# Layer norm, linear attention and an FP4 feed-forward on 8 cores: loads and turns reordered at the start and the change of phase, VectorE's grid passes interleaved, block scales made by GpSimd

## What was changed

The units of the first two groups are put in another order (16 of q first, then k and v); the norms of later groups are placed by tables made for it. GpSimd makes the scale of a phase 1 job (times 1/6, at least 1e-12), VectorE only the reciprocal. Between the two grid passes of a half stand the next job's maximum (half 0) or a unit's result (half 1). At the start GpSimd has `slot(0)` ahead of `stats(0)`, `slot(1)` behind `stats(1)`, and waits for the four turns of group 0 before it loads the second half of wq; wk follows `slot(2)`, wv units 5 and 6. In the last group of phase 1 the turns of wd stand at other units and the stores of the convolution behind the next load; at the change of phase the other turns of wd and the loads of wp are spread out.

```diff
         g_, l = u // UPG, u % UPG
-        if g_ in (0, NG - 1):
+        if u < 2 * UPG:
+            if u < 16:
+                return "q", u, 0, u // 8
+            return "kkvv"[u % 4], (u - 16) // 4, u % 2, (u - 16) // 16
+        if g_ == NG - 1:
             if l < 8:
-                return "q", l, 0
-            return "kkvv"[(l - 8) % 4], 4 * g_ + (l - 8) // 4, l % 2
+                return "q", 8 * g_ + l, 0, g_
+            return "kkvv"[(l - 8) % 4], 4 * g_ + (l - 8) // 4, l % 2, g_
         i, r = l // 6, l % 6
-        return ("q", 2 * i + r // 3, 0) if r % 3 == 0 else ("kv"[r % 3 - 1], 4 * g_ + i, r // 3)
+        return ("q", 8 * g_ + 2 * i + r // 3, 0, g_) if r % 3 == 0 else ("kv"[r % 3 - 1], 4 * g_ + i, r // 3, g_)
...
     v_before = [0] * (NU + 1)
-    last_of = {}
+    first_of_group, last_of_group, last_of = {}, {}, {}
     for u in range(NU):
-        kind, i, h = unit(u)
+        kind, i, h, g_ = unit(u)
         kq_before[u + 1] = kq_before[u] + (kind != "v")
...
         last_of[kind, i] = u
-    def states_after(u):
-        return [i for i in range(max(0, 4 * (u // UPG) - 1), 4 * (u // UPG) + 4) if last_of["v", i] + 2 == u]
+        last_of_group[g_] = u
+        first_of_group.setdefault(g_, u)
+    states_after = {last_of["v", i] + 2: i for i in range(NT - 1)}
+    sums_at, stats_at, norm_at, turn_at = {}, {}, {}, {}
+    for i in range(4, NT):
+        g_, k = i // 4, i % 4
+        if g_ == 1:
+            u0, at = 0, ((0, 1, 3, 4), (1, 4), (2, 3, 5, 6), (2, 3, 5, 6))
+        elif g_ == 2:
+            u0, at = UPG, ((0, 2, 11, 13), (3, 14), (9, 10, 16, 17), (10, 11, 17, 18))
+        else:
+            u0, at = (g_ - 1) * UPG, ((0, 2, 9, 11), (3, 12), (5, 6, 14, 15), (6, 7, 15, 16))
+        sums_at.setdefault(u0 + at[0][k], []).append(i)
+        norm_at.setdefault(u0 + at[2][k], []).append(i)
+        turn_at.setdefault(u0 + at[3][k], []).append(i)
+        if k % 2:
+            stats_at.setdefault(u0 + at[1][k // 2], []).append(i // 2)
...
+        def job_scale(g, n, width):
+            nb = width // 16
+            g.wait_ge(s_red, n + 1)
+            g.sig(g.e.tensor_scalar(bs(n, nb), bs(n, nb), 1.0 / 6.0, 1e-12, ALU.mult, ALU.max), s_sg)
+        def job_recip(v, n, width):
+            nb = width // 16
+            v.wait_ge(s_sg, n + 1)
+            if n >= 2:
+                v.wait_ge(s_y, n - 1)
+            v.sig(v.e.reciprocal(brs[:, n % 2, 0:nb], bs(n, nb)), s_rcp)
         def job_scales(v, n, width):
...
+            grid_pass(v, n, h, width, c, 0)
+            grid_pass(v, n, h, width, c, 1)
+        def grid_pass(v, n, h, width, c, k):
             lo, w = hw_of(width, h)
             y = yv(n)[:, lo:lo + w]
-            v.wait_ge(s_abs, 2 * n + h + 1)
-            v.sig(v.e.scalar_tensor_tensor(y, c[:, 0:w], GRID, y, ALU.max, ALU.subtract), s_t)
-            v.wait_prev()
-            v.sig(v.e.scalar_tensor_tensor(y, c[:, 0:w], GRID, y, ALU.max, ALU.subtract), s_q)
+            if k == 0:
+                v.wait_ge(s_abs, 2 * n + h + 1)
+            else:
+                v.wait_ge(s_t, 2 * n + h + 1)
+            v.sig(v.e.scalar_tensor_tensor(y, c[:, 0:w], GRID, y, ALU.max, ALU.subtract), s_q if k else s_t)
...
                 if g_ >= 2 and i % 4 == 0:
-                    y.wait_ge(s_u, UPG * (g_ - 1))
+                    y.wait_ge(s_u, last_of_group[g_ - 2] + 1)
                     y.wait_ge(s_dxn[g_ % 2], g_ // 2)
...
                 g_, l = u // UPG, u % UPG
-                if g_ + 1 < NG:
-                    if l in (6, 7, 15, 16):
-                        turn_xn(4 * (g_ + 1) + (6, 7, 15, 16).index(l))
-                        if nload < NT + 2:
-                            load_x(nload)
-                            nload += 1
-                    if l == 20:
-                        store_xn(g_ + 1)
+                for k in turn_at.get(u, []):
+                    turn_xn(k)
+                    if nload < NT + 2:
+                        load_x(nload)
+                        nload += 1
+                if g_ + 1 < NG and l == 20:
+                    store_xn(g_ + 1)
                 for n in unit_slots.get(u, []):
...
                 if g_ == NG - 1:
-                    if l in (10, 12, 14, 16):
-                        turn_wd(l - 10)
                     if l == 0:
...
                         load_xhc(1)
-                    if l % 3 == 2:
-                        q = l // 3
-                        store_loc(q)
-                        if q + 2 < CLEAD:
-                            load_xhc(q + 2)
+                    if l % 3 == 2 and l // 3 + 2 < CLEAD:
+                        load_xhc(l // 3 + 2)
+                    if l in (11, 14, 17, 20):
+                        turn_wd((l - 11) // 3 * 2)
+                    if l % 3 == 0 and l:
+                        store_loc(l // 3 - 1)
+            store_loc(CLEAD - 1)
...
                 load_xhc(q)
+            for gk in (8, 10, 12):
+                turn_wd(gk)
             for j in range(NT + 1):
...
                     turn_h(j - 1, 2)
+                if j == 1:
+                    turn_wd(20)
                 if j < NT:
...
                     turn_h(j, 0)
-                    if j == 0:
-                        for gk in (8, 10, 12):
-                            turn_wd(gk)
                     if j + 1 < NT:
...
                         y.sig(e.dma_start_transpose(out=xqfm[(j + 1) % 2][:], in_=O[:, n % 3, :]), s_ot[n % 3])
+                    if j == 0:
+                        turn_wd(14)
                     q = CLEAD + 2 * j
...
                     if j == 0:
-                        for gk in range(14, DC, 2):
-                            turn_wd(gk)
+                        turn_wd(16)
                     y.wait_ge(s_att, j + 1)
...
                     y.sig(e.dma_start_transpose(out=xam[:], in_=att[:]), s_tat)
+                    if j == 0:
+                        turn_wd(18)
                     q = CLEAD + 2 * j + 1
...
             for u in range(NU):
-                g_, l = u // UPG, u % UPG
-                kind, i, h = unit(u)
+                kind, i, h, g_ = unit(u)
                 xg = xnfm[g_ % 2]
...
                     t.wait_ge(s_ve, v_before[b + 1])
-                if l == 0:
+                if u == first_of_group[g_]:
                     for k in range(2):
...
                 if kind == "q":
-                    if g_ == 0 and l % 2 == 0:
-                        t.wait_ge(s_wq[l // 2], 1)
+                    if g_ == 0 and i % 2 == 0:
+                        t.wait_ge(s_wq[i // 2], 1)
                     for kc in range(KC):
-                        ins = e.matmul(ubank(u), wq[:, i, kc, :], xg[:, kc, :], start=(kc == 0), stop=False)
+                        ins = e.matmul(ubank(u), wq[:, i % KC, kc, :], xg[:, kc, :], start=(kc == 0), stop=False)
                 else:
...
                 t.sig(ins, s_u)
-                for k in states_after(u):
-                    state(k)
+                if u in states_after:
+                    state(states_after[u])
...
+            def grid1(n, h, k):
+                if 0 <= n < NJ1:
+                    grid_pass(v, n, h, width_of(n), psC1, k)
             def first_half(n):
-                if 0 <= n - 2 < NJ1:
-                    job_grid(v, n - 2, 0, width_of(n - 2), psC1)
+                grid1(n - 2, 0, 0)
                 if n < NJ1:
                     w_max(n)
-            def second_half(n):
-                if 0 <= n - 2 < NJ1:
-                    job_grid(v, n - 2, 1, width_of(n - 2), psC1)
-                if n < NJ1:
-                    job_scales(v, n, width_of(n))
+                grid1(n - 2, 0, 1)
+            def second_half(n, k):
+                grid1(n - 2, 1, k)
+                if k and n < NJ1:
+                    job_recip(v, n, width_of(n))
...
                 first_half(n)
-                second_half(n)
+                second_half(n, 0)
+                second_half(n, 1)
             nq = 0
             for u in range(NU):
-                kind, i, h = unit(u)
+                for n in unit_slots.get(u - 1, []):
+                    second_half(n, 0)
+                kind, i, h, _ = unit(u)
                 if kind != "v":
...
                     v.sig(e.scalar_tensor_tensor(dst, expo[:, m % 2, :], 1.0, ubank(u), ALU.min, ALU.max), s_kq)
+                for n in unit_slots.get(u - 1, []):
+                    second_half(n, 1)
                 for n in unit_slots.get(u, []):
                     first_half(n)
-                for n in unit_slots.get(u - 1, []):
-                    second_half(n)
...
                 g_, l = u // UPG, u % UPG
-                kind, i, h = unit(u)
+                kind, i, h, _ = unit(u)
                 a.wait_ge(s_u, u + 1)
...
                     a.sig(e.activation(expo[:, m % 2, :], ubank(u), AF.Exp, bias=mone[:]), s_ex)
-                if l and unit(u - 1)[0] == "q":
+                if u and unit(u - 1)[0] == "q":
```

(43 more changed lines are left out.)

## The program it belongs to

```python
def fp4_quant_dequant(v):            # blocks of 16 along the last dim
    scale = maximum(max(abs(vb)) / 6.0, 1e-12)
    q = GRID[searchsorted(MID, abs(vb / scale))] * sign(vb / scale) * scale
fp4_linear = lambda v, w: fp4_quant_dequant(v) @ fp4_quant_dequant(w).T

xn = layernorm(x)                    # x: 16 x 2048 x 1024, f32
q, k, v = elu(xn @ Wq.T) + 1, elu(xn @ Wk.T) + 1, xn @ Wv.T   # 16 heads of 64
kv, ks = sum_n k v^T, sum_n k        # per sequence and head
att = (q @ kv) / maximum(q . ks, 1e-6)
local = conv3(xn) + conv_b           # depthwise, 3 taps along the sequence
s = (att + local) @ Wp.T + bp
h = silu(fp4_linear(xn, w_gate)) * fp4_linear(xn, w_up)       # 2816 wide
out = x + s * silu(fp4_linear(h, w_down))
```

## Where the time went without the edit

| what | value |
| --- | --- |
| median of 3 runs | 1655.79 us |
| profiled execution, its own time | 1658.06 us |
| its span on the slowest core (1) | 1656.5 us |
| busy share of the span: PE, DVE, ACT, POOL | 89%, 70%, 44%, 60% |
| 0 to 52 us: PE busy, DMA share | 0.11 us, 1.04 |
| 52 to 100 us: PE busy, DMA share | 36.04 us, 0.94 |
| 100 to 530 us: PE busy, DVE busy, DMA share | 351.85 us, 333.62 us, 0.76 |
| 530 to 560 us: PE busy | 21.66 us |
| 560 to 610 us: PE busy, DMA share | 23.61 us, 0.85 |
| 610 to 1656 us: PE busy | 1035.23 us |
| chain that ended last: PE, DVE, issue, DMA | 62%, 11%, 8%, 6% |

### One profiled run, no edit

How to read it: one execution, slowest core, us unless ns; L and a number is a source line. 1 busy time by engine, 2 the same in 40 slices (tenths; PEclk the granted TensorE clock), 3 DMA queues, 4 the chain that set the end, 5 groups by cost and what they waited for, 6 DMA issues and landing times.

```text
span 1656.5 us, 26465 instructions; the slowest of 8 cores (1643.8 to 1656.5 us)
## 1 busy us (share of the span) xinstructions
PE 1468.5 (89%) x7488; PEld 692.0 (42%) x7488; DVE 1158.2 (70%) x1852; ACT 733.1 (44%) x1210; POOL 999.5 (60%) x675
## 2 busy tenths in 40 slices
PE   0488888887887749999999999999999999999997
PEld 0133333333333314454445444544444444444443
DVE  1487877787883437777777777777777777777764
ACT  3266556666555414443444344434443444343221
POOL 3366656566665436676667666756775676666443
PEclk9899999999999979999999999999999999999999
DMA  9986686897884494455444544554455445544432
GB/s 173 230 224 187 194 212 177 214 217 182 212 209 96 92 166 102 95 105 120 88 95 107 119 88 95 109 117 89 94 111 115 91 94 110 114 92 91 89 75 53
DMA packets 400369, 217.02 MB, mean 131 GB/s; under 512 B 341344, under 2 KB 375136, under 8 KB 399712
## 3 DMA queue, kind: packets, MB, share of 16 engines
q1 hardware_dynamic: 388736, 198.55, 53.7%
q0 software_dynamic: 2272, 8.39, 3.6%
q10 hardware_dynamic: 9216, 8.39, 1.6%
HBM read 110.15 MB, written 47.97 MB: 95 GB/s over the span
## 4 chain that ended last, share of the span: by engine, by line
PE 62%; DVE 11%; issue 8%; DMA 6%; ACT 5%; POOL 4%; SPq 4%; ACTq 0%; DVEq 0%; POOLq 0%
PE psGU L714 36%; PE psD L690 18%; PE psGU L742 6%; DVE Y L358 4%; POOL O L384 3%; DVE Y L360 3%; DVE bscale L340 2%; SPq L450 2%; ACT expo L957 2%; DMA X<-x 2%; DMA xqf<-O 1%; ACT xqf L904 1%; PE psGU L768 1%; DMA qfm_d<-qst 1%; PE psGU L744 1%
## 5 line engine op out<-in xcount | busy, mean ns | idle before, releaser
L384 POOL TENSOR_TENSOR O<-Y,bscale 128x768 bf16<-128x768 f32 (+1 forms) x196 | 367.9, 1877 | 308.0 <-DVE Y L360 308.0
L376 ACT ACTIVATE psC<-Y 128x512 f32<-128x512 f32 (+1 forms) x392 | 218.5, 574 | 501.6 <-POOL Y L367 325.4
L367 POOL TENSOR_TENSOR Y<-Y,brs 128x1024 f32<-128x1024 f32 (+1 forms) x127 | 237.0, 1866 | 265.7 <-DVE brs L351 262.7
L714 PE MATMUL psGU<-wgT_q,xqf 128*128 128x512 bf16 (+1 forms) x1536 | 338.9, 364 | 28.3 <-DMA xqf<-O 18.7
L714 PE MATMUL psGU<-wuT_q,xqf 128*128 128x512 bf16 (+1 forms) x1536 | 336.1, 362 | 0.0
L690 PE MATMUL psD<-wdT_q,hqfm 128*128 128x512 bf16 x1408 | 326.1, 380 | 1.5 <-DMA hqfm<-O 1.5
L360 DVE SCALAR_TENSOR_TENSOR Y<-psC,Y 128x512 f32<-128x512 f32 (+1 forms) x392 | 260.5, 665 | 41.6 <-DVE Y L358 0.9
L358 DVE SCALAR_TENSOR_TENSOR Y<-psC,Y 128x512 f32<-128x512 f32 (+1 forms) x392 | 257.1, 656 | 43.5 <-ACT psC L376 39.5
L714 PEld LDWEIGHTS psGU<-wgT_q,xqf 128*128 128x128 bf16 x1536 | 149.4, 98 | 184.0 <-issue 32.9
L714 PEld LDWEIGHTS psGU<-wuT_q,xqf 128*128 128x128 bf16 x1536 | 150.6, 98 | 154.9 <-issue 1.7
L690 PEld LDWEIGHTS psD<-wdT_q,hqfm 128*128 128x128 bf16 x1408 | 135.4, 98 | 154.4 <-issue 3.5
(11 more groups left out here) (70 smaller groups left out, 1312.9 us busy)
## 6 DMA issues: line engine op xcount, KB each, us to landing
X<-x SPq DMA_DIRECT2D x63, 512.0 KB, 4.8
out<-X SPq DMA_DIRECT2D x32, 512.0 KB, 2.7
W<-wg SPq DMA_DIRECT2D x22, 512.0 KB, 5.0
W<-wu SPq DMA_DIRECT2D x22, 512.0 KB, 5.8
xhc<-xnfm_d SPq DMA_DIRECT2D x64, 128.5 KB, 2.7
W<-wd SPq DMA_DIRECT2D x16, 512.0 KB, 6.8
qfm_d<-qst ACTq DMA_DIRECT2D x64, 128.0 KB, 3.4
xnfm_d<-xnfm SPq DMA_DIRECT2D x8, 1024.0 KB, 6.3
```

The costliest lines, as they stand in the source:

```text
L367: g.sig(g.e.tensor_tensor(yv(n)[:, 0:width].rearrange("p (b k) -> p b k", k=16), src.rearrange("p (b k) -> p b k", k=16), brs[:, n % 2, 0: ...
L376: a.sig(a.e.activation(c[:, 0:w], yv(n)[:, lo:lo + w], AF.Abs, scale=SHIFT), s_abs)
L384: g.sig(g.e.tensor_tensor(O[:, n % 3, 0:width].rearrange("p (b k) -> p b k", k=16), yv(n)[:, 0:width].rearrange("p (b k) -> p b k", k=16), ...
L714: ins = e.matmul(psGU[:, 2 * pr + k, 0:cw], xqfm[j % 2][:, kc, :], w[:, kc, c0:c0 + cw], start=(kc == 0), stop=(kc == KC - 1))
```

## On the chip

Change in run time: +3.9%.

The changed kernel takes 1725.94 us (median of 4 runs, 1718.98 to 1941.55) beside 1658.49 us for the kernel before in the same runs. The ratio is 1.0389 with a 95% interval of 1.033 to 1.0449: slower by 4%. The run of 1941.55 us, in which four cores had a granted clock of 0.81, is left out of the ratio, and so are such slow runs in the experiments; the other three took 1718.98, 1721.1 and 1730.79 us.

What follows compares the result with a forecast made beforehand. TensorE, busy almost without a gap in phase 2, was taken as the bound, so earlier gains reach the end. The sum was 1655.8 - 8 - 2 - 15 = about 1631 us, range 1612 to 1650 us.

Steps and rivals of the forecast that it cites:

- phase 2 passes every loss on: Phase 2 keeps TensorE busy almost without a gap, so time lost or won before it reaches the end.
- The start: Start of phase 1: first matmul 12 us sooner, about 4 us given back by q units in a row; net -8 us.
- the forecast 40: Start of phase 1: the first matmul was put near 40 us, where TensorE had begun at 51.89 us.
- sixteen q units in a row: Start of phase 1: these pass through three store buffers while loads are still crowded, giving back about 4 us.
- held back from a crowded start: Start: six of eight q, k and v weight pieces load later, wv in units 5 and 6; no separate size.
- Steady phase 1: Phase 1 after the start: interleaved VectorE passes against a new wait, nearly cancelling; counted as -2 us.
- a new wait for ScalarE's Abs: Steady phase 1: each result stands behind a grid pass needing Abs, issued after Exp; about as large as the saving.
- what the interleaving saves: Steady phase 1: two dependent VectorE passes no longer stand back to back; saving about as large as the new wait.
- strongest way to the other side: Phase 1: Abs wait costs VectorE 0.6 us in some 68 slots (40 us), kernel about 1668 us; slower given 0.05.
- The rival, GpSimd's scale in the chain of a slot: Phase 1, follow-up's rival: GpSimd's scale between product and output holds up the chain; 1695 to 1708 us; no chance given.
- The change of phase: Between phases 1 and 2: moving three wd turns ahead and spreading wp loads wins most of 18.71 us back; -15 us.
- The wait that was aimed at: Change of phase: TensorE stood 18.71 us before 608.24, the second token tile's turn being issued behind three wd turns.

## Looking back

### Why the prediction was wrong

The kernel was forecast at 1631 us, 25 us faster; it took 1725.94 us beside 1658.49 us, 4% slower. Two causes make nearly all of it. The new order of the units, with the wv loads where they now stand, stalls TensorE at the start (46.4 us ahead of the ninth unit on the slowest core). The new order of VectorE's work makes VectorE wait for ScalarE ahead of the results that TensorE needs (48.9 us, 50 times, in groups 2 to 6). With VectorE's order put back the ratio to the kernel before fell from 1.0389 to 1.0207, with the scales put back on VectorE too to 1.0138 (the intervals overlap), and with the order of the units put back as well to 0.9968.

1. **That phase 2 passes every loss on** held: from the first projection to the end the two profiled cores differ by 0.8 us, and the start and the steady part alone make 66.7 of the 72.2 us.

2. **The start, forecast at -8 us: the step that failed worst.** The first matmul came at 36.1 us, even sooner than the forecast 40, and up to unit 8 some 8 us were won (74.1 us in place of 82.2, median of the cores). The failure was in pricing "sixteen q units in a row" only by their store buffers (4 us). Units 9 to 16 are those of group 1, so its tokens are now needed at unit 8 and not at 24, while loading, statistics, norms and turns of that group had not moved as far: its last turn was issued at 91.5 us, when TensorE had been idle since 77.7. The two casting loads of wv, which the forecast counted as held back from a crowded start, had come at 58.5 us before, clear of the turns; issued at 83.6 and 89.9 us, they ran beside the last two turns of group 1, which then took over 31 us each (32.4 for the last), and TensorE stood 46.4 us. With wv held back until the turns had landed, the last of them reached TensorE 3.75 us after its issue, and the wait fell to 17.2 us; about half of what that won was given back within the next eight q units, where the stores did cost something: VectorE waited 8.6 us for one of the three store buffers beside the wv loads. With the order of the units put back, and with it the place of the wv loads (in a kernel that also had VectorE's work as before), the 32nd q or k unit ended at 174.4 us in place of 193.9, and the ratio to the kernel before went from 1.0138 to 0.9968. So the order of the units is the main cause: holding wv back alone moved that unit by 6.8 us. The gain that the forecast did see, an earlier first matmul, is worth about nothing by itself: unit 16 ended at 114.3 us against 115.6 before. TensorE fills its four banks and waits 14 us, since VectorE takes out the first result behind four slots of FP4 jobs, and the fourth waits for a weight tile (in the changed kernel until 53.99 us, first result at 59.49, against 62.65 before). It was not the second half of wq, held behind the turns: that had landed by 53.3 us, 7 us before TensorE went on.

3. **Steady phase 1, forecast at -2 us: the mechanism was named, and the term was mis-sized.** Groups 2 to 6 took 334.8 us in place of 306.5, so +28, of which 2.6 are work on v that the new order of units moved into them. The forecast set a new wait for ScalarE's Abs against what the interleaving saves and called them about equal. The saving was small: the two dependent passes stood 0.11 us apart before (one ended at 251.96 us, the next began at 252.07), and instructions that do not depend on each other overlap by 0.08 us (one ended at 251.36, the next began at 251.28), so an estimate is 0.2 us for each of the 90 pairs in these groups, 17 us of VectorE's time. The wait was 48.9 us there (38.5 in the 260 us from 220 to 480), and it stood ahead of the result that frees TensorE's bank. With VectorE's order alone put back it was 1.4 us from 220 to 480, the groups took 312.4 us, and the kernel took 1696.5 us on average of two runs. What TensorE lost was idle time and speed in about equal parts: as a mean over the cores it was idle 70.0 us in place of 56.7, and its busy time grew by 14.9 us at a mean granted clock of 0.93 in place of 0.97; with the order put back it was idle 55.9 us, at 0.95. The forecast had no term for slower matmuls. Its strongest way to the other side held this wait at 40 us for some 68 slots, but its terms (-8, -15, +40) add up to about 1673 us and not to its 1668. The rival, GpSimd's scale in the chain of a slot, is out: with the scales alone put back the same stretch took 334.6 us. Nearly all of the stretch is accounted for: with scales and order back it took 310.1 us, 2.6 of them the moved work, and with the order of the units back too 307.4.

4. **The change of phase, forecast at -15 us: it failed too.** The wait that was aimed at did vanish, but the turns on SyncE's queue are one sequence, and TensorE needed the last of them within 73 us of the first work of phase 2 (623.68 to 696.25 us). Moving the second token tile's turn forward put the turns of h and of the last piece of wd behind; they cost 5.7 and 10.3 us of the same 18.7. (The loads of wp, which the forecast put in that queue, are issued by GpSimd.) With the old order put back the stretch from the last unit to the first projection took 82.9 us, beside 84.7 to 88.6 in kernels with the new one. What was changed in the last group of phase 1 was not run alone; its stretch took 61.8 us in place of 61.0.

The Trainium skill, in "DMA: Bandwidth & Descriptors", section "SWDGE vs HWDGE vs iDMA", says that DMAs issued by GpSimd and by SyncE feed different internal queues of the same engines, which take turns between them. This trace agrees so far as the two share the engines: one turn took 32.4 us beside the casting loads, under 4 us without them. That they take turns is not shown here.

### What to carry to other kernels

When work is reordered so that a stage is wanted sooner, follow its inputs all the way back (load, statistics, norm, turn, and the buffers between) and price the unit at which each is ready; an earlier first matmul is no gain where the engine that takes its result out is not ready. Before filling the gap between two dependent instructions, read how long it is (0.11 us here), and do not put work that waits for another engine ahead of the result that frees the bottleneck's buffer. A wait removed from a queue that issues in order reappears at whatever was moved behind: count what the consumer needs from the whole sequence.

### What was not expected of the hardware

- A transposing DMA of 128x1024 bf16 took 32.4 us from issue to landing beside two casting loads (1024 KB each), and reached its reader within 3.75 us when they were held back. Nor were turns alone slow: a load of x, a load of a weight tile and a store that SyncE issued from 84 to 92 us took 33.1, 33.5 and 32.6 us. In 45 to 60 us, with TensorE nearly idle, and in 78 to 124 us the DMA share was above 1.0 all the same, at 211 and 131 GB/s:

```profile
45.00:60.00 15.00, 0.78 (x4) 0.17 (x2) 5.46 (x9) 3.02 (x5) 6.74 (x6) 0.66 1.03 211
60.00:78.00 18.00, 11.55 (x36) 3.98 (x36) 10.18 (x17) 12.54 (x22) 10.07 (x13) 0.81 1.08 268
78.00:124.00 46.00, 0.00 (x0) 0.02 (x1) 5.90 (x9) 7.51 (x11) 8.76 (x12) 0.53 1.04 131
```

  (Columns: stretch, its length, busy us of PE, PEld, DVE, ACT, POOL, granted clock, DMA share, GB/s.) Here a full DMA share did not mean that many bytes moved.
- The length of that stall differed between cores that run the same program on their own data: unit 9 ended between 105.0 and 129.8 us, against 93.4 to 99.0 with wv held back.
- The small scale operation (128x64 or 128x48, f32) took 0.43 us on GpSimd and 0.20 us on VectorE, medians of 69 and 196.
